# One branch to the general attention paths at the end of the program, in place of one in each of three layers

## The chip, the cores and the metric

One core of a Trainium2 chip runs the whole program. The metric is the device time of one execution in microseconds (us), taken as the median of several executions; less is better.

## The reference, cut to what matters

Four attention layers and four feed-forward layers alternate on 2048 tokens (two sequences of 1024) of 128 numbers. Behind each stands a residual addition and a layer norm:

```python
x = _layernorm(x + _L0_attn_ref(x, ...)); x = _layernorm(x + _L0_ffn_ref(x, ...))   # 8 heads of 128; experts
x = _layernorm(x + _L1_attn_ref(x, ...)); x = _layernorm(x + _L1_ffn_ref(x, ...))   # 16 heads of 64, half causal; affine norm
x = _layernorm(x + _L2_attn_ref(x, ...)); x = _layernorm(x + _L2_ffn_ref(x, ...))   # 16 heads of 8; 2 of 8 experts
x = _layernorm(x + _L3_attn_ref(x, ...)); x = _layernorm(x + _L3_ffn_ref(x, ...))   # 8 heads of 64; gate network, 2 of 8 experts
```

The attentions use a softmax over the keys. A softmax subtracts the largest score of a row before it takes exponentials, which changes nothing unless they overflow or vanish.

## The kernel before, in words

Python functions emit the program layer by layer. Each calls `add(...)` with one function per engine, and at the end every engine's functions are emitted in the order of `stages`. Engines wait for each other by semaphores only. There are five queues: TensorE (PE), VectorE (DVE), ScalarE (ACT), GpSimd (POOL) and SyncE (SP), which issues most DMAs.

Attentions 1, 2 and 3 take exponentials without subtracting the maxima ("direct" paths), and collect the sums of the softmax, or their reciprocals, in `rec_all`. `check` (line 460) looks whether all of them are in a safe range: three VectorE instructions (lines 468 to 470) count the good ones of each partition into `within`, TensorE sums the partitions by a matmul with ones (line 476), and VectorE writes `flag` (line 472). `otherwise` (line 488) then lets SyncE, TensorE, ScalarE and VectorE wait for the flag, load it into a register and branch (line 497): where a sum wasn't safe, the layer is computed again by a general path with maxima, which is emitted inside the branch. With the inputs of the measurement it is skipped. `rec_all` and `half`, the scratch of the check, are used again by later layers.

Around the three branches:

- Layer 1: the last additions to the residual `res` are at line 1341. Then come the check, the branch, and in `ffn_1` the load of affine rows (`affine_of`, line 1744), a double norm that begins with the statistics of line 299, and `post_norm` (a norm, then the transposes of line 270 and the copies of line 277).
- Layer 2: `norm_bank` (lines 2791 and 2793) normalises the outputs. Then come the check, the branch, transposes (line 270), the output projection (line 3274), additions (line 3265), and `post_norm`. The next layer's router is at line 1968.
- Layer 3: additions at line 1341, check, branch, an affine norm, `post_norm`. The next layer begins with a gate network (`ffn`), whose weights and tokens VectorE splits into high and low parts (lines 929 and 933); ScalarE's exponentials (line 1875) wait for TensorE, and also for credits (`hid_done`) that VectorE gives behind the splits.

The first feed-forward layer and the expert layers `sparse_experts` hold no branch on the flag. The last thing of the program is a norm (lines 299 to 342) and the store of the output by SyncE (line 3297). `each_turn` and a few loops emit hardware loops over pairs or groups of heads.

`going_on(name, turns, per)` gives a semaphore that several layers share and remembers how far they raise it, so that each layer waits for values above those of the layer before it; `sem(name)` gives a new one.

Of the kernel before, what the change touches and what calls it, by code (L numbers as in the profile page):

```python
# [24 lines left out]
ALU = mybir.AluOpType  # L25
# [74 lines left out]
def program(nc, d, out, only=None):  # L100
# [3 lines left out]
    with ctx:  # L104
# [5 lines left out]

        def over(name, base, column, shape, dt=F32R):


            return nc.alloc_sbuf_tensor_at(name, shape, dt, offset=place[base] + 4 * column)

        def sem(name):
            return ctx.enter_context(nc.semaphore(name))
# [39 lines left out]
        within = sb("within", [P, 2])  # L157
# [51 lines left out]
        count = {"affine": 0, "norm": 0, "turned": 0, "flag": 0}  # L209
# [278 lines left out]
        def otherwise(general):  # L488

            n, at = count["flag"], len(stages)  # L490
            general()
            inner = stages[at:]
            del stages[at:]

            def part(eng, engine, end):
                eng.wait_ge(flag_ready, n)
                with eng.If(eng.value_load(flag[:], min_val=0, max_val=1)):
                    for stage in inner:
                        if engine in stage:
                            stage[engine](eng)  # L500
                    end()

            over = shared_sem("over")

            def sync(sp):
                part(sp, "sync", lambda: sp.sem_inc(over, 1))

            def tensor(pe):
                part(pe, "tensor", lambda: pe.drain().then_inc(over, 1))

            def scalar(act):
                part(act, "scalar", lambda: act.drain().then_inc(over, 1))

            def vector(dve):
                before = dve_step.base + dve_step.n

                def clear():
                    dve.wait_ge(over, 3)
                    for x in shared_sems.values():
                        dve.sem_clear(x)  # L520

                part(dve, "vector", clear)
# [412 lines left out]
        def attention_64_direct(name, heads, masked, shared, src, places, start_res, free):  # L935
# [42 lines left out]
            x_split = sem(name + "d_x_split")  # L978
# [56 lines left out]
            def sync(sp):  # L1035

                sp.wait_ge(*free)
                sp.dma_start(stage, weights_of(0)).then_inc(stage_loaded, 16)
                if shared:
                    sp.dma_start(wv[:, 0:P + DK], d[name + "_kv"]).then_inc(w_loaded, 16)  # L1040
                else:
                    sp.dma_start(wv[:, 0:heads * DK], d[name + "_wv"]).then_inc(w_loaded, 16)
                    sp.dma_start(v_bias, d[name + "_bv"].broadcast_to((P, heads * DK))).then_inc(w_loaded, 16)
                for h in range(2):
# [3 lines left out]
                                 ).then_inc(w_loaded, 16)  # L1048
# [16 lines left out]
                def body(turn, first=False, last=False):  # L1065
                    if not last:
                        sp.wait_ge(w_ready.sem, w_ready.here(turn, 1))
                        sp.dma_start(stage, weights_of(turn + 1)).then_inc(stage_loaded, 16)
# [9 lines left out]
            def tensor(pe):  # L1078
                pe.wait_ge(w_loaded, 48 if shared else 64)
# [112 lines left out]
                for idx, bank in enumerate(first_banks):  # L1192
                    pe.wait_ge(x_split, pieces[idx][1] + 1)
# [2241 lines left out]
```

## Time and profile before

| | |
|---|---|
| three executions | 2333.57, 2339.2, 2338.4 us; median 2338.4 |
| profiled execution | 2334.54 us, its span 2332.5 us |
| busy TensorE matmul / VectorE / ScalarE / GpSimd | 1924.8 / 1393.6 / 1226.4 / 204.7 us |
| chain that ended last, by engine | PE 61%, issue 13%, DVE 12%, POOL 6%, ACT 5%, DMA 2% |
| mean granted TensorE clock | 0.908 of full speed |

The span runs from the first to the last instruction of the profiled execution. The chain is followed back from the last instruction, at each step to what released it; "issue" is time in which the engine waited for nothing that the profile shows. Busy time is an average over very different stages, so what counts here is read from the timeline around single instructions: an idle stretch stands in brackets, with the engine and line that ended it as far as the profile can tell.

### The profile page before, as it was taken

Reading aid. Unit: us, or ns where it says so; the run is one execution under the profiler, and the core shown is the slowest. Engines: PE = TensorE matmul, PEld = TensorE weight load, DVE = VectorE, ACT = ScalarE, POOL = GpSimd, SP = SyncE. Lnnn points to the kernel's source line nnn. Section 1 sums busy time; section 2 is a strip of 40 time slices with the busy share of each in tenths; the row PEclk is TensorE's granted clock in tenths of the full one; section 3 lists DMA queues with packets and bytes.
Section 4 is the critical chain, followed back from the end, with each engine's and each line's share of the span. In section 5 each row is a group of like instructions: output and inputs, shape, how many; then the busy total and the mean of one; then the engine's idle time right before and its main releaser. Section 6 shows DMA issues by size and latency. Waiting matters only on the chain.

```text
span 2332.5 us, 31141 instructions
## 1 busy us (share of the span) xinstructions
PE 1924.8 (83%) x10159; PEld 1102.3 (47%) x10159; DVE 1393.6 (60%) x3033; ACT 1226.4 (53%) x1822; POOL 204.7 (9%) x209
## 2 busy tenths in 40 slices
PE   6999999937599999999369999739828999935893
PEld 2555555526355555555222222238724555424673
DVE  3777777651776777676584452153376665666565
ACT  3555555413465556655259999623335555533442
POOL 0000000023000000000000000044400000003532
PEclk9999999958699999999679999959959999966997
DMA  9300000021100000000100000032110000020311
GB/s 225 1 1 1 1 0 0 1 96 51 50 13 22 21 21 21 19 11 19 29 1 1 1 0 1 2 124 63 48 33 10 11 20 10 19 93 20 87 43 50
DMA packets 87179, 72.26 MB, mean 31 GB/s; under 512 B 29184, under 2 KB 76048, under 8 KB 86800
## 3 DMA queue, kind: packets, MB, share of 16 engines
q1 hardware_dynamic: 80912, 57.94, 10.2%
q0 software_dynamic: 6144, 12.76, 1.7%
q8 instruction: 68, 1.11, 0.2%
q14 instruction: 55, 0.45, 0.1%
HBM read 47.81 MB, written 22.67 MB: 30 GB/s over the span
## 4 chain that ended last, share of the span: by engine, by line
PE 61%; issue 13%; DVE 12%; POOL 6%; ACT 5%; DMA 2%; SPq 0%; DVEq 0%; ACTq 0%; POOLq 0%
PE ot L1142 10%; PE s L1125 6%; PE s L683 5%; PE ot L694 5%; PE s L1127 5%; PE ot L2929 5%; PE s L2954 4%; PE mm L651 4%; POOL f_rows L2107 3%; POOL sp_outs L2114 3%; PE mm L1165 2%; ACT probs L3007 2%; DVE stats L299 1%; PE mm L671 1%; PE mm L1112 1%
## 5 line engine op out<-in xcount | busy, mean ns | idle before, releaser
L1244 ACT ACTIVATE probs<-s,zeros 128x1024 f32<-128x1024 f32 (+4 forms) x384 | 343.9, 919 | 303.6 <-PE s L1127 191.2
L1321 DVE TENSOR_TENSOR big_c<-big_c,probs 128x1024 f32<-128x1024 f32 (+4 forms) x288 | 249.9, 896 | 82.2 <-ACT probs L1244 80.5
L1142 PE MATMUL ot<-probs,big_c 128*64 128x512 f32 (+3 forms) x1280 | 296.5, 575 | 0.0
L3007 ACT ACTIVATE probs<-s,zeros 128x1024 f32<-128x1024 f32 x256 | 267.3, 1113 | 34.3 <-PE s L2954 32.6
L1125 PE MATMUL s<-a1d_q_rows,a1d_k_high 128*128 128x512 f32 (+3 forms) x384 | 157.6, 411 | 7.2 <-DVE a1d_x_lo L933 7.2
L683 PE MATMUL s<-q_ch,k_ch 128*128 128x512 f32 (+3 forms) x384 | 153.7, 500 | 0.0
L788 ACT ACTIVATE probs<-s,zeros,half 128x1024 f32<-128x1024 f32 (+7 forms) x128 | 106.7, 834 | 87.4 <-PE s L683 78.3
L2954 PE MATMUL s<-q_ch,k_ch 64*128 64x512 bf16 x512 | 142.5, 386 | 9.1 <-ACT probs L3007 7.3
L694 PE MATMUL ot<-probs 128*128 128x512 f32 (+3 forms) x384 | 148.5, 496 | 0.1
L1127 PE MATMUL s<-a1d_q_rows,a1d_k_low 128*128 128x512 f32 (+3 forms) x384 | 142.6, 371 | 0.0
L2929 PE MATMUL ot<-probs,wide_w 128*32 128x512 f32 x1024 | 137.2, 609 | 1.1 <-ACT probs L3007 0.4
L1142 PEld LDWEIGHTS ot<-probs,big_c 128*64 128x64 f32 x1280 | 74.7, 135 | 122.9 <-issue 107.0
L651 PE MATMUL mm<-wide_w,x_ch 128*128 128x384 f32 (+1 forms) x256 | 118.1, 546 | 11.1 <-ACT probs L758 9.5
L2097 POOL IOTA f_x_row<- 128x32 int32 x8 | 1.4, 203 | 1369.7 <-DVE x_tok L317 942.2
L855 DVE TENSOR_TENSOR nrm<-nrm,probs 128x896 f32<-128x896 f32 (+6 forms) x112 | 76.9, 686 | 66.3 <-ACT probs L788 66.3
L1125 PE MATMUL s<-a3d_q_rows,a3d_k_high 128*128 128x512 f32 x256 | 108.6, 424 | 6.3 <-DVE a3d_x_lo L933 5.8
L2189 PE MATMUL ot<-f_w_raw,f_hid_t 128*128 x736 | 101.0, 281 | 14.2 <-DVE f_hid_t L2363 14.2
L270 PE MATMUL mm<-const,x_tok 128*128 128x128 f32 x96 | 23.2, 423 | 107.6 <-DVE x_tok L317 97.4
L1125 PEld LDWEIGHTS s<-a1d_q_rows,a1d_k_high 128*128 128x128 f32 x384 | 73.3, 191 | 76.6 <-ACT probs L1244 31.0
L2114 POOL DMA_INDIRECT sp_outs<-f_rows_in x92 | 94.8, 1031 | 136.6 <-ACT f_rows_in L2246 121.0
L1127 PE MATMUL s<-a3d_q_rows,a3d_k_low 128*128 128x512 f32 x256 | 101.0, 395 | 0.0
L2954 PEld LDWEIGHTS s<-q_ch,k_ch 64*128 64x128 bf16 x512 | 28.2, 94 | 153.6 <-ACT probs L3007 140.1
(366 smaller groups left out, 3585.3 us busy)
## 6 DMA issues: line engine op xcount, KB each, us to landing
out_w<-rec_dram SPq DMA_DIRECT2D x48, 256.0 KB, 3.9
f_w_raw<-in_f_w SPq DMA_DIRECT2D x16, 512.0 KB, 6.5
f_rows<-zero_row SPq DMA_DIRECT2D x4, 1518.0 KB, 15.8
f_rows_in<-f_rows SPq DMA_DIRECT2D x12, 396.0 KB, 5.8
f_raw<-in_f_w SPq DMA_DIRECT2D x8, 514.0 KB, 7.6
f_rows_in<-f_rows SPq DMA_DIRECT2D x8, 330.0 KB, 5.9
nrm<-sp_outs SPq DMA_DIRECT2D x4, 512.0 KB, 4.8
nrm_ch<-sp_outs SPq DMA_DIRECT2D x4, 512.0 KB, 4.7
```

The lines of the kernel that those rows point to most:

```text
L651: nc.tensor.matmul(project_bank[:, 0:3 * D], x_ch[:, tile * P:(tile + 1) * P], wqkv[:, bass.ds((t * 2 + u // 2) * (3 * D), 3 * D)], start= ...
L683: ins = nc.tensor.matmul(dst[:, a:z], k_ch[:, b, k * P:(k + 1) * P], q_ch[:, b, a:z], start=True, stop=not own)
L694: ins = nc.tensor.matmul(ot[:, a:z], v[u][:, k, :], probs[:, k % RING, a:z], start=(k == 0), stop=(k == TB - 1 or z <= CH and k == TB // 2 ...
L1125: nc.tensor.matmul(dst[:, a:z], k_over[u][:, keys], q_rows[:, u, a:z], start=True, stop=False)
L1127: ins = nc.tensor.matmul(dst[:, a:z], k_under[u][:, keys], q_rows[:, u, a:z], start=False, stop=not own)
L1142: ins = nc.tensor.matmul(ot[h * DK:(h + 1) * DK, a:z], v[:, b, k, 0 if shared else h, :], probs[:, (2 * k + h) % RING, a:z], start=(k == 0 ...
L1244: nc.scalar.activation(probs[:, i % RING, low:T], s[h][:, low:T], ACT.Exp, bias=zeros[:], scale=scale).then_inc(exp_done.sem, 1)
L1321: nc.vector.tensor_tensor(part, part, probs[:, i % RING, low_of(k):T], ALU.add).then_inc(summed.sem, 1)
L2114: gp.indirect_dma_start(out=outs, out_offset=bass.IndirectOffsetOnAxis(ap=rows[:, g, D:D + 1].bitcast(U32), axis=0), in_=rows[:, g, 0:D], ...
L2929: ins = nc.tensor.matmul(ot[DV * h:DV * (h + 1), c * CH:(c + 1) * CH], v_one[:, b, k, h, :], probs[:, (k % 2) * G2 + h, c * CH:(c + 1) * C ...
L2954: ins = nc.tensor.matmul(s[i % 2][:, c * CH:(c + 1) * CH], k_rows[rows_of(h), b, h // 2, k * P:(k + 1) * P], q_rows[rows_of(h), b, h // 2, ...
L3007: nc.scalar.activation(probs[:, (k % 2) * G2 + h, :], s[i % 2][:], ACT.Exp, bias=zeros[:], scale=D2 ** -0.5).then_inc(exp_done.sem, 1)
```

## The change

The program is now emitted twice by `whole()`. In the first pass `otherwise` emits nothing, so no layer branches, and the checks of layers 1, 2 and 3 only count into three columns of `within`; each stands behind its layer's last `post_norm`. Ahead of the last norm `decide` sums the three columns by accumulating matmuls and writes the flag once. Behind the last norm `once_more` puts the second pass, now with every general path, into a single branch on all five engines, GpSimd too. Only if it is taken, a handshake clears the semaphores and the whole network is computed again. The store follows. TensorE gets one new wait, for the last normalised values of layer 2, where the branch stood. So that both passes have semaphores and views enough, `sem` and `over` remember what they gave out, and some semaphores of the direct attentions, the affine loads and the expert exchange are shared by `going_on`.

```diff
         def over(name, base, column, shape, dt=F32R):
+            if name not in views:
+                views[name] = alloc_over(name, base, column, shape, dt)
+            return views[name]
...
         def sem(name):
-            return ctx.enter_context(nc.semaphore(name))
+            if name not in sems:
+                sems[name] = ctx.enter_context(nc.semaphore(name))
+            return sems[name]
...
-        within = sb("within", [P, 2])
+        within = sb("within", [P, 3])
...
         def check(width):
+            n = count["flag"]
             count["flag"] += 1
-            n = count["flag"]
+            count["entries"] += P * width
             sums, good = rec_all[:, 0:width], half[:, 0:width]
 
             def vector(dve):
                 dve_step.done(dve, nc.vector.tensor_scalar(good, sums, 1.0 / SAFE, None, ALU.is_ge))
                 dve_step.done(dve, nc.vector.scalar_tensor_tensor(good, sums, SAFE, good, ALU.is_le, ALU.mult))
-                nc.vector.tensor_reduce(within[:, 0:1], good, AX.X, ALU.add).then_inc(counted, 1)
-                dve.wait_ge(counted, 2 * n)
-                nc.vector.tensor_scalar(flag[:], mm[0:1, 0:1], float(P * width), None, ALU.is_lt).then_inc(flag_ready, 1)
+                nc.vector.tensor_reduce(within[:, n:n + 1], good, AX.X, ALU.add).then_inc(counted, 1)
+
+            add(vector=vector)
+
+        def decide():
+            n, entries = count["flag"], count["entries"]
+
+            def vector(dve):
+                dve.wait_ge(counted, n + 1)
+                nc.vector.tensor_scalar(flag[:], mm[0:1, 0:1], float(entries), None, ALU.is_lt).then_inc(flag_ready, 1)
 
             def tensor(pe):
-                pe.wait_ge(counted, 2 * n - 1)
-                nc.tensor.matmul(mm[0:1, 0:1], within[:, 0:1], ones_f[:], start=True, stop=True).then_inc(counted, 1)
+                pe.wait_ge(counted, n)
+                for x in range(n):
+                    ins = nc.tensor.matmul(mm[0:1, 0:1], within[:, x:x + 1], ones_f[:], start=(x == 0), stop=(x == n - 1))
+                ins.then_inc(counted, 1)
...
         def otherwise(general):
-            n, at = count["flag"], len(stages)
+            if not again["pass"]:
+                return
...
+        def once_more(whole):
+            at = len(stages)
...
+            again["pass"] = 1
+            whole()
             inner = stages[at:]
             del stages[at:]
 
-            def part(eng, engine, end):
-                eng.wait_ge(flag_ready, n)
+            def part(eng, engine, gate):
+                eng.wait_ge(flag_ready, 1)
                 with eng.If(eng.value_load(flag[:], min_val=0, max_val=1)):
+                    gate()
                     for stage in inner:
                         if engine in stage:
                             stage[engine](eng)
-                    end()
...
-                with dve.Else():
-
-                    dve.sem_inc(dve_step.sem, dve_step.base + dve_step.n - before)
...
-            add(sync=sync, tensor=tensor, scalar=scalar, vector=vector)
+            add(sync=sync, tensor=tensor, scalar=scalar, vector=vector, pool=pool)
...
-            stage_loaded, w_loaded = sem(name + "d_stage_loaded"), sem(name + "d_w_loaded")
+            stage_loaded = going_on("direct_stage_loaded", PAIRS, 16)
+            w_loaded = going_on("direct_w_loaded", 1, 48 if shared else 64)
...
-            check(H1 * NT)
             otherwise(lambda: attention_64("a1", H1, True, False, x_ch, start_res))
...
-            check(H3 * NT)
             otherwise(lambda: attention_64("a3", H3, False, True, nrm_ch, start_res))
             affine_norm(res, res, affine[2], affine[3], plus=x_tok)
             post_norm()
+            check(H3 * NT)
...
             sparse_experts("f3", True, choose, weigh, (norm_ready, count["norm"]), gate_over)
+            if not again["pass"]:
+                decide()
             norm(res, x_tok)
...
             norm_twice(res, res, gain, shift)
             post_norm()
+            check(H1 * NT)
...
             without_maxima()
-            check(2 * TURNS * NI)
             otherwise(with_maxima)
+            add(tensor=lambda pe: pe.wait_ge(sems["a2f_o_normed"], 4 * TURNS))
             turn(o_tok, nrm_ch, loaded=True)
             add(tensor=project, vector=add_out)
             post_norm()
+            check(2 * TURNS * NI)
...
-        start()
-        for name in layers:
-            layer_of[name]()
-
+        whole()
+        n_last = count["norm"]
         stored = sem("stored")
-        n_last = count["norm"]
+        once_more(whole)
```

## Rows read from the trace of the kernel before

**Rows 1.** Chain that ended last, in order of time: start us, length us, what

```profile
1143.14 3.46 issue
...
1500.50 4.46 issue
...
2056.82 3.16 issue
```

**Rows 2.** Timeline, first flag: start us, us, engine, line, operation, count, [idle before <-releaser]

```profile
1129.85 1.14 SPq L1062 DMA_DIRECT2D out_w<-rec_dram  x2
...
1139.78 0.69 DVE L1341 TENSOR_TENSOR res<-res,mm 128x512 f32<-128x512 f32 x1 [1.02 <-PE mm L1165]
...
1141.29 0.42 DVE L470 TENSOR_REDUCE within<-half 128x1 f32<-128x256 f32 x1
...
1141.99 0.14 DVE L472 TENSOR_SCALAR flag<-mm 1x1 int32<-1x1 f32 x1 [0.28 <-PE mm L476]
1143.19 0.35 SPq L1744 DMA_DIRECT2D affine_w<-in_f_affine  x1
1146.71 3.19 DVE L299 BATCH_NORM_STATS2 stats<-res 128x6 f32<-128x128 f32 x16 [4.58 <-DMA affine_w<-in_f_affine]
```

**Rows 3.** Line 497, the three branches: duration ns min/median/max, first and last start

```profile
L497 DVEq TENSOR_LOAD <-flag x3: 316/328/556, 1142.2 to 2056.1; - x3
...
L497 PEldq COMPARE_BRANCH  x3: 3462/3670/3743, 1143.1 to 2056.8; - x3
```

**Rows 4.** Timeline, second flag and the layer after it

```profile
1498.53 0.29 DVE L2793 TENSOR_TENSOR nrm<-mm,rec_all 128x128 f32<-128x128 f32 x1
...
1504.96 3.76 PE L270 MATMUL mm<-const,nrm 128*128 128x128 f32 x16 [4.66 <-issue]
...
1531.14 0.29 DVE L1974 TENSOR_TENSOR small<-mm,route_w 128x128 f32<-128x128 f32 x1 [7.05 <-PE mm L1968]
```

**Rows 5.** Windows there: length, busy PE PEld DVE ACT POOL, PEclk, DMA, GB/s

```profile
1499.00:1500.00 1.00, 0.00 (x0) 0.00 (x0) 0.93 (x3) 0.00 (x0) 0.00 (x0) 0.51 0.00 0
1508.00:1510.00 2.00, 1.32 (x9) 0.93 (x8) 0.00 (x0) 1.07 (x2) 0.00 (x0) 0.68 0.00 0
```

**Rows 6.** Timeline, third flag

```profile
2054.06 0.69 DVE L1341 TENSOR_TENSOR res<-res,mm 128x512 f32<-128x512 f32 x1 [1.02 <-PE mm L1165]
...
2055.36 0.29 DVE L470 TENSOR_REDUCE within<-half 128x1 f32<-128x128 f32 x1
...
2060.09 3.19 DVE L299 BATCH_NORM_STATS2 stats<-res 128x6 f32<-128x128 f32 x16 [4.01 <-issue]
```

**Rows 7.** Timeline, start of the last gate network

```profile
2084.75 0.43 DVE L929 CAST f3g_w_hi<-out_w 128x512 fp32r<-128x512 f32 x1
...
2089.47 0.69 DVE L933 TENSOR_TENSOR f3g_x_lo<-x_ch,f3g_x_hi 128x512 fp32r<-128x512 f32 x1
...
2089.72 0.69 ACT L1875 ACTIVATE big_b<-s,out_w 128x512 f32<-128x512 f32 x1 [2.63 <-PE s L1845]
```

**Rows 8.** Timeline, VectorE at the start of the third attention

```profile
1186.30 0.82 DVE L2842 TENSOR_TENSOR big_b<-big_c 128x256 f32<-128x256 f32 x2 [6.37 <-ACT big_c L2891]
```

**Rows 9.** Timeline, end of the program

```profile
2300.40 2.19 PE L2189 MATMUL ot<-f_w_raw,f_hid_t 128*128 x16
...
2312.65 4.42 DVE L2372 SCALAR_TENSOR_TENSOR res<-nrm_ch,col,res 128x128 f32<-128x128 f32 x16 [11.36 <-DMA nrm_ch<-sp_outs]
...
2325.41 1.63 DVE L317 TENSOR_SCALAR x_tok<-res,mean_var,rstd 128x128 f32<-128x128 f32 x6 [0.17 <-ACT x_tok L342]
2327.07 0.38 SPq L3297 DMA_DIRECT2D out<-x_tok  x1
```

**Rows 10.** Waits of SyncE's queue: line, releaser, us in total, times, longest

```profile
SPq L104 <- DMA out<-x_tok: 4.7, 1, 4.7
```

**Rows 11.** Timeline, PE, two routers of 32 matmuls each

```profile
491.56 6.99 PE L1968 MATMUL mm<-route_w,x_ch 128*128 128x8 f32 x32 [0.68 <-ACT x_ch L277]
...
1526.74 4.29 PE L1968 MATMUL mm<-route_w,x_ch 128*128 128x8 f32 x32 [0.68 <-ACT x_ch L277]
```

More of the change, by code:

```diff
@@ L208, in program @@
         ids_ready, zero_ready = sem("ids_ready"), sem("zero_ready")
-        count = {"affine": 0, "norm": 0, "turned": 0, "flag": 0}
+        counts_at_first = {"affine": 0, "norm": 0, "turned": 0, "flag": 0, "entries": 0}
+        count = dict(counts_at_first)
+        again = {"pass": 0}
         rises_so_far = {}
@@ L488, in otherwise, with barrier, goes_on, sync @@
         def otherwise(general):
-            n, at = count["flag"], len(stages)
-            general()
+            if not again["pass"]:
+                return
+            over, cleared = shared_sem("over"), going_on("general_cleared", 1, 2)
+            def barrier(value, clear):
+                def goes_on(eng):
+                    eng.wait_ge(cleared.sem, cleared.here(0, value))
+                def sync(sp):
+                    sp.sem_inc(over, 1)
+                    goes_on(sp)
+                def tensor(pe):
+                    pe.drain().then_inc(over, 1)
+                    goes_on(pe)
+                    pe.drain()
+                def scalar(act):
+                    act.drain().then_inc(over, 1)
+                    goes_on(act)
+                    act.drain()
+                def vector(dve):
+                    dve.wait_ge(over, 3 * value)
+                    if clear:
+                        for x in shared_sems.values():
+                            dve.sem_clear(x)
+                    dve.drain().then_inc(cleared.sem, 1)
+                add(sync=sync, tensor=tensor, scalar=scalar, vector=vector)
+            barrier(1, False)
+            general()
+            barrier(2, True)
+        def once_more(whole):
+            at = len(stages)
+            begin, end = sem("begin_again"), sem("all_at_end")
+            count.update(counts_at_first)
+            dve_step.turn(0, 0, 0)
+            counted_on = [f"sparse_{x}{h}" for x in ("sent", "returned") for h in range(B)]
+            for name, x in rises_so_far.items():
+                if name not in counted_on:
+                    x[1] = 0
+            again["pass"] = 1
+            whole()
             inner = stages[at:]
             del stages[at:]
-            def part(eng, engine, end):
-                eng.wait_ge(flag_ready, n)
+            def part(eng, engine, gate):
+                eng.wait_ge(flag_ready, 1)
                 with eng.If(eng.value_load(flag[:], min_val=0, max_val=1)):
+                    gate()
                     for stage in inner:
@@ L500, in part, with gate, pool @@
                             stage[engine](eng)
-                    end()
-            over = shared_sem("over")
             def sync(sp):
-                part(sp, "sync", lambda: sp.sem_inc(over, 1))
-            def tensor(pe):
-                part(pe, "tensor", lambda: pe.drain().then_inc(over, 1))
-            def scalar(act):
-                part(act, "scalar", lambda: act.drain().then_inc(over, 1))
-            def vector(dve):
[L515 to L522, printed above, removed]
-                with dve.Else():
-                    dve.sem_inc(dve_step.sem, dve_step.base + dve_step.n - before)
-            add(sync=sync, tensor=tensor, scalar=scalar, vector=vector)
+                def gate():
+                    sp.wait_ge(end, 3)
+                    sp.sem_inc(end, 1)
+                    sp.wait_ge(begin, 1)
+                    sp.sem_inc(end, 1)
+                part(sp, "sync", gate)
+            def tensor(pe):
+                def gate():
+                    pe.drain().then_inc(end, 1)
+                    pe.wait_ge(begin, 1)
+                    pe.drain()
+                part(pe, "tensor", gate)
+            def scalar(act):
+                def gate():
+                    act.wait_ge(end, 1)
+                    act.drain().then_inc(end, 1)
+                    act.wait_ge(begin, 1)
+                    act.drain()
+                part(act, "scalar", gate)
+            def pool(gp):
+                def gate():
+                    gp.wait_ge(end, 2)
+                    gp.drain().then_inc(end, 1)
+                    gp.wait_ge(begin, 1)
+                    gp.drain()
+                part(gp, "pool", gate)
+            def vector(dve):
+                def gate():
+                    dve_step.turn(0, 0, 0)
+                    dve.wait_ge(end, 4)
+                    for name, x in sems.items():
+                        if x is not begin and name not in counted_on:
+                            dve.sem_clear(x)
+                    dve.sem_inc(begin, 1)
+                part(dve, "vector", gate)
+            add(sync=sync, tensor=tensor, scalar=scalar, vector=vector, pool=pool)
         def wait(eng, rises, turn, n):
@@ L1078, in tensor @@
             def tensor(pe):
-                pe.wait_ge(w_loaded, 48 if shared else 64)
+                pe.wait_ge(w_loaded.sem, w_loaded.here(0, 48 if shared else 64))
                 if shared:
@@ L1733, in affine_of @@
         def affine_of(name, n):
-            loaded = sem(name + "_affine_loaded")
+            loaded = going_on(f"affine_loaded{AFFINE_AT[name]}", 1, 16)
             at = AFFINE_AT[name]
@@ L3284, in attention_2, with whole @@
             post_norm()
+            check(2 * TURNS * NI)
         layer_of = {"a0": attention_0, "a1": attention_1, "a2": attention_2, "a3": attention_3,
                     "f0": ffn_0, "f1": ffn_1, "f2": ffn_2, "f3": ffn_3}
-        start()
-        for name in layers:
-            layer_of[name]()
+        def whole():
+            for x in (affine_free, tokens_split, route_loaded):
+                x.clear()
+            affine_free.update({0: 0, 4 * D: 0})
+            start()
+            for name in layers:
+                layer_of[name]()
+        whole()
+        n_last = count["norm"]
         stored = sem("stored")
-        n_last = count["norm"]
+        once_more(whole)
+        assert count["norm"] == n_last
         def store(sp):
```

40 lines of the change are left out of this document (21 added, 19 removed).

## The prediction

> **What bounds the kernel now.** I read the chain that ended last first, then the timeline around each piece of it that no instruction explains. The chain is mostly TensorE, but between layers it runs through VectorE alone, and in the attention layers 1, 2 and 3 it ends in a piece called "issue" of 3.2 to 4.5 us, in which no engine computes [rows 1]. The timeline puts each of them right behind a write of the flag [rows 2, 4, 6]. After the write every engine but GpSimd loads the flag into a register (about 0.3 to 0.6 us on VectorE) and branches past the general path. On TensorE's queue the branch itself lasts 3.5 to 3.7 us [rows 3]; on VectorE the branch record is short, and the time shows as the issue piece behind it. So the kernel stands still three times, for one decision each.
>
> **The change part by part.**
>
> *First branch (layer 1).* VectorE's last addition to the residual ends at 1139.78 + 0.69 = 1140.47, and the statistics of the next norm start at 1146.71 [rows 2]. Between them lie three instructions of the check, one matmul, the flag, the load and the branch. All of it leaves this place. Is something else late then? The statistics wait for the affine rows, whose load SyncE issues at 1143.19, behind its own branch; the row even names that load as the releaser [rows 2]. But without a branch SyncE comes to this load right after the last spread of the reciprocals, issued by 1129.85 + 1.14 = 1131.0, and for f1 the load waits for nothing. It took at most 1146.71 − 1143.19 = 3.5 us, so it lands near 1134.5, well before 1140.47. The statistics can then follow the addition: gain 6.2 us. Were the load not early but issued when the additions end, 3.5 us of it would return: lower bound 2.7.
>
> *Second branch (layer 2).* The last normalised values are written at 1498.53 + 0.29 = 1498.82, TensorE's transposes start at 1504.96 [rows 4]. The new wait on a2f_o_normed stands on TensorE alone, behind finished work; queued behind it are those same transposes. It is met as soon as the values are written: gain 6.1 us. In the old place the clock was half when the transposes began (0.51 already at 1499, 0.68 on average at 1508 to 1510) [rows 5]; they may meet another level now, see the first rival.
>
> *Third branch (layer 3).* The last addition ends at 2054.06 + 0.69 = 2054.75, the statistics start at 2060.09, with nothing but issue ahead of them [rows 6]: gain 5.3 us.
>
> *The checks that move.* Each is three VectorE instructions: from 1140.47 to 1141.29 + 0.42 = 1141.71, 1.2 us for 256 columns; from 2054.75 to 2055.36 + 0.29 = 2055.65, 0.9 us for 128 [rows 2, 6]. Behind layer 1's norm the next thing VectorE really needs comes after an idle stretch of 6.4 us [rows 8], behind layer 2's after 7.0 us spent waiting for the router [rows 4]. Both hide 1.2 us; without that cover each would cost 1.2. The third doesn't hide. Behind it VectorE splits weights and tokens of the gate network without a gap, from 2084.75 to 2089.47 + 0.69 [rows 7], and ScalarE's first exponential starts at 2089.72, 0.25 us after VectorE's last split began. The row names a matmul as the releaser, but in the code ScalarE also waits for credits that VectorE gives only behind those splits, and ScalarE had been idle for 2.6 us. So I take the whole 0.9 us as a loss; the other end is 0.
>
> *decide().* TensorE's accumulating matmuls (three columns of within) follow its last work at 2300.40 + 2.19 = 2302.6; VectorE comes to its wait at 2312.65 + 4.42 = 2317.1 [rows 9]. The wait is met by then, so what stays is one flag instruction, 0.14 us [rows 2]: loss 0.14. Behind it on VectorE stands the last norm.
>
> *The one branch.* SyncE, TensorE and GpSimd can load the flag from 2317.2 on, and the output isn't stored before 2327.07 [rows 9]: 9.8 us of cover for SyncE, against 4.6 us from flag to the next instruction at the first branch (1142.13 to 1146.71) [rows 2]. VectorE is the one engine that can't begin before the norm ends, at 2325.41 + 1.63 = 2327.04. Its 4.6 us then end near 2331.6. SyncE's output DMA is issued by 2327.45 and waited for 4.7 us [rows 9, 10], until 2332.15. So the branch fits, with only 0.5 us to spare: 0, upper bound 1 us. The Trainium skill speaks against any such branch ("Runtime: NRT & Kernel Launch", Instruction fetch mechanics): a taken branch whose target lies outside the loaded window of code has to fetch a page first, which is why unrolled code is preferred. The issue pieces agree that skipping costs microseconds. By that rule a longer jump still fetches only its page, so the long jump at the end should cost what the three short ones did.
>
> *Shared semaphores, remembered views, more code behind the end.* Same waits at other values: 0.
>
> Sum: 6.2 + 6.1 + 5.3 − 0.9 − 0.14 = 16.5 us (16.56). Bounds: 13.0 with the late affine load; 17.4 if the third check hides too. The profiled execution took 2334.54 us (its span 2332.5), which gives 2318.0. The three unprofiled runs have the median 2338.4 and the mean 2337.1, which give 2321.9 and 2320.6. Their spread of 5.6 us is a third of the gain, so I forecast between them: 2321.
>
> **The rivals.**
>
> *Clock phase.* Everything behind layer 1 comes 6 to 17 us earlier, and TensorE's clock need not rise and fall at the same instructions. Two routers of 32 matmuls took 6.99 and 4.29 us [rows 11]; the slow one lies in a stretch at half clock. If the later router and the 32 matmuls of layer 2's projection both fall to the slow side, 2 × 2.7 = 5.4 us return: 2326. The other way, the 16 transposes of 3.76 us [rows 4] could run up to twice as fast: 2319. For it: the 0.51 and 0.68 show the level changing right here [rows 5]. Against it: there is no reason for a bias, so most of this stays inside the noise.
>
> *New fetches in the loops.* The code of layers 2 and 3 now lies elsewhere, since the general paths no longer stand between. Each of the two layers jumps back in a loop. If such a jump paid what the branches paid, 3.46 us [rows 1], once in each loop, 6.9 us return: 2328; on two engines in turn, 13.8: 2335. Against it: the chain shows no piece of that length inside these layers now. The Trainium skill's rule on taken branches named above would allow it; the trace, so far, shows it only where code is skipped.
>
> *Hidden checks not hidden.* If VectorE's two idle stretches aren't slack, 2.4 us return: 2323.
>
> *Slower.* The single branch has to skip a second copy of the whole program on every engine. If the price grows with the distance, VectorE's branch sets the end. It costs from 5.1 us on (4.6 + 0.5), and the kernel is slower by 0.3% only from about 5.1 + 16.5 + 7 = 28.6 us on, six times the row: then 2346 or more. Rows 1 speak against it: three skips over different paths differ by 1.3 us only.
>
> *It does nothing.* Excluded for the branches in the first pass, since the program no longer emits them there.
>
> **How the numbers follow.** A measurement of this kernel tells about 0.3% (7 us) from no change, so faster means under 2331.4. Forecast as summed, clock noise of 2 us included: 0.70. Clock phase beyond that: 0.12. Checks not hidden: 0.04. Loop fetches: 0.09, a third of it beyond 2331.4. Branch at the end costing a few microseconds: 0.03. Slower: 0.02. The range runs from 2315 (the profiled run's 2318.0 less the faster clock case and some noise) to 2329 (the loops once). Faster 0.93, same 0.05, slower 0.02.
>
> **What would show it.** In the changed profile the additions that end layers 1 and 3 should be followed by the statistics at once, the normalised values of layer 2 by the transposes within 0.1 us, and no issue piece over 3 us should stand there. The check should stand ahead of the gate network's splits, and ScalarE's first exponential 0.9 us later relative to the norm. Line 497's successor should show one branch an engine, VectorE's after the last norm, and SyncE's wait for the output should still end the span. The prediction fails if VectorE or another engine drains after that, or if a new issue piece appears in layers 2 or 3.

## The result and the profile after

The changed kernel takes 2316.7 us (median of 4 executions, 2315.0 to 2316.9), the kernel before 2336.6 us beside it: ratio 0.9914, 95% interval 0.9896 to 0.9931. So it is faster by about 0.9%, 4.3 us under the forecast and inside the range. The profiled execution took 2316.57 us, its span 2314.7 us against 2332.5 us: 17.8 us less.

The timeline after layer 1 (columns as in [rows 2]), which answers to [rows 2]:

```profile
1130.03 1.15 SPq L1153 DMA_DIRECT2D out_w<-rec_dram  x2
1131.21 0.58 SPq L1834 DMA_DIRECT2D affine_w<-in_f_affine  x1
...
1139.88 0.69 DVE L1432 TENSOR_TENSOR res<-res,mm 128x512 f32<-128x512 f32 x1 [1.02 <-PE mm L1256]
1140.60 3.19 DVE L310 BATCH_NORM_STATS2 stats<-res 128x6 f32<-128x128 f32 x16
```

No bracket stands behind the statistics any more: they follow the addition, which ends at 1140.57, in 0.03 us, and SyncE issues the affine load 9.4 us ahead of them. The same holds behind layer 3's last addition, beside [rows 6]:

```profile
2040.85 0.69 DVE L1432 TENSOR_TENSOR res<-res,mm 128x512 f32<-128x512 f32 x1 [1.02 <-PE mm L1256]
2041.58 3.19 DVE L310 BATCH_NORM_STATS2 stats<-res 128x6 f32<-128x128 f32 x16
```

The timeline of layer 2 answers to [rows 4]:

```profile
1492.53 0.29 DVE L2886 TENSOR_TENSOR nrm<-mm,rec_all 128x128 f32<-128x128 f32 x1
...
1492.88 1.09 PE L281 MATMUL mm<-const,nrm 128*128 128x128 f32 x8 [0.73 <-DVE nrm L2886]
1494.21 1.15 PE L281 MATMUL mm<-const,nrm 128*128 128x128 f32 x8 [0.24 <-ACT nrm_ch L288]
1496.03 4.06 PE L3367 MATMUL mm<-wide_w,nrm_ch 128*128 128x128 f32 x32 [0.67 <-ACT nrm_ch L288]
...
1513.44 7.00 PE L2058 MATMUL mm<-route_w,x_ch 128*128 128x8 f32 x32 [0.67 <-ACT x_ch L288]
...
1520.47 0.29 DVE L2064 TENSOR_TENSOR small<-mm,route_w 128x128 f32<-128x128 f32 x1 [8.35 <-PE mm L2058]
```

The transposes follow 0.06 us behind the last value and run faster than the 3.76 us of [rows 4], but the router now takes 7.00 us where it took 4.29. The reason is in the windows (length, busy PE, PEld, DVE, ACT, POOL, granted clock, DMA share, GB/s), beside [rows 5]:

```profile
1498.00:1500.00 2.00, 2.00 (x17) 1.86 (x16) 1.38 (x2) 0.00 (x0) 0.00 (x0) 1.00 0.00 0
...
1504.00:1506.00 2.00, 0.00 (x0) 0.00 (x0) 1.83 (x21) 0.00 (x0) 0.00 (x0) 0.50 0.00 0
...
1516.00:1518.00 2.00, 2.00 (x11) 2.00 (x11) 0.00 (x0) 0.00 (x0) 0.00 (x0) 0.50 1.02 408
```

The granted clock no longer falls in the stall before the transposes. It falls while TensorE waits for the norm and stays at 1.2 GHz for the whole router. In the kernel before it fell in this wait as well, but was back at 2.4 GHz when the router began, and fell once more in the router's last part, at 1529.7. Windows of the kernel before:

```profile
1516.00:1518.00 2.00, 0.00 (x0) 0.00 (x0) 1.97 (x16) 0.00 (x0) 0.00 (x0) 0.52 0.00 0
...
1526.80:1529.60 2.80, 2.80 (x26) 2.80 (x26) 0.00 (x0) 0.00 (x0) 0.00 (x0) 1.00 1.03 411
1529.80:1531.00 1.20, 1.20 (x7) 1.14 (x6) 0.00 (x0) 0.00 (x0) 0.00 (x0) 0.50 1.00 410
```

The start of the gate network and the end of the program answer to [rows 7] and [rows 9]:

```profile
2066.24 0.23 DVE L480 TENSOR_SCALAR half<-rec_all 128x128 f32<-128x128 f32 x1
...
2067.03 0.42 DVE L1019 CAST f3g_w_hi<-out_w 128x512 fp32r<-128x512 f32 x1
...
2071.98 0.69 ACT L1965 ACTIVATE big_b<-s,out_w 128x512 f32<-128x512 f32 x1 [3.18 <-DVEq L1974]
...
2297.83 0.15 DVE L493 TENSOR_SCALAR flag<-mm 1x1 int32<-1x1 f32 x1
2297.90 3.17 DVE L310 BATCH_NORM_STATS2 stats<-res 128x6 f32<-128x128 f32 x16
...
2306.18 1.63 DVE L328 TENSOR_SCALAR x_tok<-res,mean_var,rstd 128x128 f32<-128x128 f32 x6 [0.16 <-ACT x_tok L353]
2307.84 0.39 SPq L3399 DMA_DIRECT2D out<-x_tok  x1
```

The branch itself is line 567 now, one an engine, and line 104 closes the program (columns as in [rows 3]):

```profile
L567 PEldq COMPARE_BRANCH  x1: 3890/3890/3890, 2298.7 to 2298.7; - x1
...
L567 DVEq TENSOR_LOAD <-flag x1: 557/557/557, 2307.9 to 2307.9; - x1
...
L567 DVEq COMPARE_BRANCH  x1: 63/63/63, 2308.8 to 2308.8; - x1
```

```profile
L104 SPq DRAIN  x1: 13/13/13, 2313.4 to 2313.4; - x1
L104 DVEq DRAIN  x1: 65/65/65, 2314.4 to 2314.4; - x1
```

SyncE has the output stored and drains at 2313.4. VectorE branches at 2308.8, reaches its drain only at 2314.4, and the program ends on it: the end of the program became 1.4 us longer.

Stage by stage, from the milestones of the two traces (us; a stage ends where the next begins):

| stage | before | after | difference |
|---|---|---|---|
| start to layer 1's last addition | 1140.47 | 1140.57 | +0.10 |
| to the statistics (first branch) | 6.24 | 0.03 | −6.21 |
| to layer 2's last normalised value | 352.11 | 352.22 | +0.11 |
| to the transposes (second branch) | 6.14 | 0.06 | −6.08 |
| to VectorE behind the router | 26.18 | 27.59 | +1.41 |
| to layer 2's final statistics | 170.26 | 169.50 | −0.76 |
| to layer 3's last addition | 353.35 | 351.57 | −1.78 |
| to the statistics (third branch) | 5.34 | 0.04 | −5.30 |
| to the gate's first split (third check) | 24.66 | 25.45 | +0.79 |
| to the selection of experts | 32.43 | 32.37 | −0.06 |
| to the final statistics | 199.92 | 198.50 | −1.42 |
| to the end of the span | 15.4 | 16.8 | +1.4 |

The sum is −17.8. The three branches gave 17.6 us; what follows asks what in them cost so much, and where the rest came from.

### The profile page after: what moved, and what is told of

The parts are those of the page before. It is cut to its first block, busy times and chain, and to the rows that moved or that the text cites. A ratio compares the mean times of both kernels' runs of the same rounds, so it can differ in the third digit from the quotient of the medians.

```text
span 2314.7 us, 31110 instructions
## 1 busy us (share of the span) xinstructions
PE 1923.7 (83%) x10159; PEld 1101.8 (48%) x10159; DVE 1392.9 (60%) x3031; ACT 1225.2 (53%) x1822; POOL 201.5 (9%) x209
## 4 chain that ended last, share of the span: by engine, by line
PE 60%; issue 13%; DVE 13%; POOL 6%; ACT 5%; DMA 2%; SPq 0%; ACTq 0%; DVEq 0%; POOLq 0%
PE ot L1233 10%; PE s L1216 6%; PE s L773 5%; PE ot L784 5%; PE s L1218 5%; PE ot L3022 5%; PE s L3047 4%; PE mm L741 4%; POOL f_rows L2197 3%; POOL sp_outs L2204 3%; PE mm L1256 2%; ACT probs L3100 2%; DVE stats L310 1%; PE mm L761 1%; PE mm L796 1%
```

## The experiments

Theory: the gain is the three stalls, each made of a check with its flag, a load of the flag, and a jump whose target has to be fetched. Rivals: the checks are the cost, or the load, or the clock. Medians taken on different chips or at different times differ by a few us (the kernel before: 2333.2 to 2336.7), so each is compared with the kernel before beside it, and small terms are read from stage lengths within one trace.

**The stalls taken apart.** Three kernels made from the one before. All three leave the general paths out and give TensorE the changed kernel's wait for layer 2's values. The first keeps checks, flags and waits, but SyncE doesn't wait, so that layer 1's affine load is issued early:

```diff
-            def part(eng, engine, end):
+            def waits(eng):
                 eng.wait_ge(flag_ready, n)
-                with eng.If(eng.value_load(flag[:], min_val=0, max_val=1)):
...
-            add(sync=sync, tensor=tensor, scalar=scalar, vector=vector)
...
+            add(tensor=waits, scalar=waits, vector=waits)
```

> The kernel before with its three checks, their matmuls, flags and the engines' waits for the flags in place, but without the loads of the flag and the three branches (the general paths are left out); SyncE doesn't wait, so it issues layer 1's affine load early. Theory (the stalls are load, jump and what follows the jump): layer 1 gains 4.5 us, layer 2 4.7 us, layer 3 4.0 us, so 2336.6 - 13.2 = 2323.4 us, with 1.5 us either way for what the clock makes of shifted matmuls. Rival A (the checks and the flag's round trip are the cost): within 1 us of 2336.6 us. Rival B (the gain of the change is the clock at other places): under 5 us gained, and not at the three branches.

The second adds the load of the flag, with SyncE waiting and loading again, so that the affine load is late as before. The third adds the branch, over one instruction:

```diff
+                eng.value_load(flag[:], min_val=0, max_val=1)
...
+            add(sync=waits, tensor=waits, scalar=waits, vector=waits)
```

> The kernel before with checks, flags, waits and each engine's load of the flag into a register, but without the three branches (the general paths are left out). It splits the stall. Theory (the jump costs, the load little): layers 2 and 3 lose only a load of 0.3 to 0.6 us each against the kernel whose loads are gone too, so they gain about 4.1 and 3.5 us on the kernel before; in layer 1 SyncE issues the affine load some 0.5 us earlier than before, and if that load ends the wait there, layer 1 gains 0.5 us, if the jump does, up to 4 us: 2324.8 to 2328.5 us. Rival (reading the flag from SBUF is what stalls): within 2 us of 2336.6 us.

```diff
-                eng.value_load(flag[:], min_val=0, max_val=1)
+                with eng.If(eng.value_load(flag[:], min_val=0, max_val=1)):
+                    eng.sem_inc(over, 1)
```

> The kernel before with its three branches, but each over one single instruction in place of a general path (the general paths are left out). Theory (a taken branch is slow because its target lies outside of the code that the engine has at hand): with the target one instruction away layers 2 and 3 stay within 0.7 us of the kernel that only loads the flag (TensorE's wait after layer 2's flag 0.9 us, not 4.7; layer 3's last addition to statistics 2.0 us, not 5.3), 2327 to 2330 us. Rival (a taken branch costs its 3.3 to 3.8 us however short): 4.7 and 5.3 us as in the kernel before, 2334.5 us.

Measured: 2321.3 us without load and branch (ratio to the kernel before 0.9936, interval 0.9917 to 0.9956), 2328.6 us with the load (0.9972, 0.9961 to 0.9984), 2326.8 us with the short branch (0.9970, 0.9958 to 0.9982). The first gains 13.2 us on the kernel before beside it, as expected; the other two lie 0.1 us above and 0.2 us below their ranges. The gap at each branch, from the end of the last addition (layers 1 and 3) or value (layer 2) to what follows:

| kernel | layer 1 | layer 2 | layer 3 |
|---|---|---|---|
| before | 6.24 | 6.14 | 5.34 |
| branch over one instruction | 5.60 | 2.65 | 2.23 |
| load, no branch | 5.62 | 2.38 | 2.03 |
| neither | 1.70 | 1.73 | 1.37 |
| changed | 0.03 | 0.06 | 0.04 |

In layers 2 and 3 the steps read off: check and flag 1.67 and 1.33 us, load 0.65 and 0.66, a branch in itself 0.27 and 0.20, and a branch over a general path 3.5 and 3.1 more. All three theories hold: the largest part is a target out of reach, neither the jump in itself nor the load. The branch's own line in the kernel with the short branch (columns as in [rows 3]), against 3462 to 3743 ns in [rows 3]:

```profile
L499 PEldq COMPARE_BRANCH  x3: 207/207/208, 1142.7 to 2053.0; - x3
```

The queues say what the time is spent on. Packets of DMA queues from 1498 to 1508 us in the kernel before (queue, kind: packets, MB, share of 16 engines), then in the one with the short branch:

```profile
q8 instruction: 2, 0.03, 1.5%
q14 instruction: 4, 0.03, 1.0%
```

```profile
q14 instruction: 1, 0.01, 0.3%
```

Six packets of code are loaded at the skip, and one in the same stretch where the target lies next door. Over the whole execution the kernel before loads 123 (68 and 55 on the two queues), the short branch and no branch 108 each, the changed kernel 117. The Trainium skill ("Runtime: NRT & Kernel Launch", Instruction fetch mechanics) says just this: a sequencer fetches code through its own DMA queue, and a taken branch out of the loaded pages waits for it. The traces agree, with 3.1 to 3.5 us for it here.

Layer 1 is different: with the load of the flag and no branch, 5.6 us stay, and the affine load, still issued behind SyncE's wait, ends them:

```profile
1147.39 3.19 DVE L304 BATCH_NORM_STATS2 stats<-res 128x6 f32<-128x128 f32 x16 [3.96 <-DMA affine_w<-in_f_affine]
```

That leads to the next pair.

**The affine load, each way.** In the kernel before, only the load moved ahead of SyncE's first branch; in the changed kernel, only the load held back:

```diff
+            early.append(len(stages))
             otherwise(lambda: attention_64("a1", H1, True, False, x_ch, start_res))
...
+            if name == "f1":
+                stages.insert(early[0], {"sync": sync})
+                add(vector=vector)
```

> The kernel before with one edit: SyncE issues the load of layer 1's affine rows ahead of its first branch, where it comes in the changed kernel; all three branches stay. Theory (in layer 1 two things end within half a microsecond of each other, the affine load and VectorE's load of the flag, jump and refill, so that taking one of them away gives next to nothing): from VectorE's flag to the statistics 4.0 to 4.5 us instead of 4.6 us, 2333 to 2334.5 us. Rival (in layer 1 only the affine load counted, since it is named as the releaser): the statistics follow 0.7 us behind the flag, 3.9 us gained, about 2330.5 us.

```diff
+                if last:
+                    sp.wait_ge(added[0], last)
                 sp.dma_start(rows, ...)
```

> The changed kernel with one wait more: SyncE issues the load of layer 1's affine rows only when the last addition of layer 1's attention is done. Theory (part of what the change gains in layer 1 is that this load moved under the last additions, so that both the jump and the load had to go): the statistics wait for the load, 3.3 to 3.6 us by the 3.5 us from issue to statistics in the kernel before, so about 2320.1 us. Rival (only the jump counted; the load lands under the statistics): 2316.7 us, within 0.5 us.

Measured: early in the kernel before, 2335.3 us (ratio 0.9998, 0.9988 to 1.0007), so nothing, where a gain of up to 0.6 us in layer 1 was expected: the gap there is 6.49 us, against 6.24; late in the changed kernel, 2320.4 us (0.9935, 0.9914 to 0.9955). The statistics of layer 1 in the first and in the second:

```profile
1148.08 2.03 DVE L299 BATCH_NORM_STATS2 stats<-res 128x6 f32<-128x128 f32 x10 [4.82 <-issue]
```

```profile
1142.83 3.19 DVE L310 BATCH_NORM_STATS2 stats<-res 128x6 f32<-128x128 f32 x16 [2.98 <-DMA affine_w<-in_f_affine]
```

With the load early, VectorE's own jump ends the wait, 4.82 us behind the flag; in [rows 2] the load was named with 4.58. So both were on the path and ended almost together, and only a change that takes away both gains the 6.2 us. Of the 3.5 us priced for a late load (3.3 to 3.6 expected), 2.98 came back.

**The third check.** It moves into a wait of VectorE in the last expert layer:

```diff
-            check(H3 * NT)
+            check(H3 * NT, late=True)
...
+                if name == "f3":
+                    later.pop(0)(dve)
                 split_in(0)
```

> The changed kernel with the third check, layer 3's, moved from behind layer 3's norm into a stretch of the last expert layer in which VectorE waits 16.5 us for ScalarE. Theory (the third check is on the path, since ScalarE's part of the gate waits for VectorE, which the check delays): the gate's first split starts 0.79 us earlier after layer 3's statistics, 24.66 us as in the kernel before in place of 25.45 us, and the end comes as much earlier, 2315.8 us. Rival (the check hides there too and the 0.79 us come from elsewhere): 25.45 us stays, 2316.6 us.

From layer 3's statistics to the gate's first split it is 24.66 us (2041.45 to 2066.11), as in the kernel before, against 25.45 in the changed one: 0.79 us, as expected. The whole time, 2318.2 us (0.9932, 0.9918 to 0.9945; 2315.8 expected), can't show so little.

**The end.** First without the branch and the second pass:

```diff
-        once_more(whole)
```

> The changed kernel without the branch at its end and without the second pass behind it (the general paths are left out). Theory (the end is set by VectorE, which drains about 5.5 us after its jump, while SyncE's store of the result is done 1.2 us earlier): the span falls by 1.1 to 1.4 us, to about 2315.4 us, and SyncE's last wait at the end goes from 1.3 us back to 0.2 us. Rival (the store ends last and the jump hides under it): no change, 2316.6 us, and the 1.4 us between store and end lies elsewhere.

Measured 2315.4 us (0.991, 0.989 to 0.993). From final statistics to the end it is 15.4 us in place of 16.8, and SyncE's last wait is 0.2 us again. The branch costs 1.4 us, all of it VectorE's. Why 5.5 us for this jump, where it took 3.2 us at the third branch? One edit holds the store until VectorE has passed:

```diff
+        behind = ctx.enter_context(nc.semaphore("behind_branch"))
...
+        add(vector=lambda dve: dve.sem_inc(behind, 1))
...
-            sp.wait_ge(norm_ready, n_last)
+            sp.wait_ge(behind, 1)
```

> The changed kernel with the output's store held until VectorE has passed the branch at the end, so that nothing is transferred beside VectorE's jump. It asks why that jump took 5.5 us (2308.9 to 2314.4) where VectorE's jumps past a general path took 3.2 us (layer 3) and 3.8 us (layer 1). Theory A (the store beside it slows the jump): 3.2 to 3.9 us from VectorE's branch to the store's issue, and from final statistics to the end of the span 9.9 + 1.1 + 3.5 + 5.5 = 20.0 us. Theory B (the longer way costs it, or this place does): 5.5 us again, 22.0 us from final statistics to the end. Either way the whole takes longer than the changed kernel, by 3.2 or 5.2 us: 2320 or 2322 us.

VectorE's branch and the mark behind it:

```profile
L567 DVEq COMPARE_BRANCH  x1: 63/63/63, 2311.4 to 2311.4; - x1
```

```profile
L3397 DVEq EVENT_SEMAPHORE  x1: 21/21/21, 2314.3 to 2314.3; - x1
```

2.8 us in place of 5.5 (5.5 to 5.6 in every profile with the changed kernel's end), over the same distance. So the store beside it slowed the jump, not the way that it jumps, and 19.2 us from final statistics to the end, nearer to 20.0 than to 22.0, decide for theory A. The packets of code show how. The last one ahead of VectorE's next instruction starts at 2312.55 in the changed kernel, 3.8 us behind the branch, just as the store's last packet ends (2312.56). With the store held back it starts 1.0 us behind the branch (2311.41 to 2312.39). From its start to VectorE's next instruction it is 1.8 and 1.9 us. The whole, 2320.8 us, is longer as expected, since the store now comes later.

If so, the jump should be hidden elsewhere. VectorE's branch moves ahead of the last sum:

```diff
-                combine(1)
+                if leave:
+                    tail.append(combine)
+                else:
+                    combine(1)
...
-                part(dve, "vector", gate)
+                part(dve, "vector", late_gate)
+                with dve.Else():
+                    last()
```

> The changed kernel with VectorE's branch put ahead of the last expert layer's final sum, where VectorE waits 11.3 us for a transfer; the sum and the last norm stand on both sides of the branch; the other engines branch at the end as before. Theory (the end is late by VectorE's jump alone): the jump hides in the wait, final statistics to end of span take 15.4 us as in the kernels without a branch at the end, in place of 16.8 us: 2315.2 us. Rival (every engine's jump at the end counts, TensorE's and ScalarE's too): 16.8 us stays, 2316.6 us. A second rival: the jump doesn't hide and stands before the sum, 2318 us or more.

From final statistics to the end it is 15.5 us: the jump is hidden. But the time doesn't fall (2316.2 us; 0.9928, 0.9914 to 0.9942). VectorE's last sum shows why:

```profile
2285.56 0.15 DVE L494 TENSOR_SCALAR flag<-mm 1x1 int32<-1x1 f32 x1 [1.55 <-PE mm L499]
2296.16 4.41 DVE L2476 SCALAR_TENSOR_TENSOR res<-nrm_ch,col,res 128x128 f32<-128x128 f32 x16 [10.46 <-DMA nrm_ch<-sp_outs]
```

With 1.55, 0.15 and 10.46 the wait for the rows is 12.2 us where it was 11.3; in the thirteen other profiles it is 11.25 to 11.37. The flag came earlier, so other engines jumped beside those transfers: seven packets of code were loaded from 2284 to 2296 us. 0.9 of the 1.3 us went back. That the other engines' jumps did it is tested below.

**The clock at the router.** Transposes of a constant fill TensorE's wait for the norm:

```diff
+            def keep_warm(pe):
+                for x in range(56):
+                    nc.tensor.transpose(s0[:, x % 4 * P:(x % 4 + 1) * P], const[:, 0:P], ident)
```

> The changed kernel with 56 more transposes of a constant into a free PSUM bank, on TensorE alone, in the 8.7 us in which it waits for the norm after layer 2. Theory (the router after layer 2 ran 7.00 us instead of 4.29 us because the granted clock had fallen to 0.50 in that wait): the granted clock stays at 1.00, the 16 transposes take 2.8 us or less instead of 3.98 us, the router 3.4 to 4.3 us, together 3.4 to 4.8 us less: 2311.8 to 2313.2 us. Rival (the router is slowed by the 400 GB/s of transfers beside it, or by what follows on VectorE): the router stays near 7 us and the time at 2316.6 us.

They took 6.28 us, less than the wait, and the clock fell all the same, only later:

```profile
1508.00:1510.00 2.00, 0.81 (x5) 0.57 (x6) 1.71 (x8) 1.93 (x5) 0.00 (x0) 1.00 0.00 0
1510.00:1512.00 2.00, 1.40 (x9) 1.19 (x9) 1.90 (x8) 1.44 (x4) 0.69 (x4) 0.78 0.00 0
1512.00:1514.00 2.00, 1.32 (x7) 0.92 (x5) 0.41 (x1) 1.17 (x2) 0.00 (x0) 0.50 0.88 260
```

The first eight of the norm's transposes took 1.43 us, but the next eight waited for normalised tokens and ran as the clock fell. All sixteen took 3.96 us, against 3.98, so the router started no earlier, and it took 7.00 us again; 2317.0 us (0.9928, 0.9914 to 0.9942). A miss: 2311.8 to 2313.2 us was expected. The numbers are those of the rival, but they don't show its cause, the transfers of some 400 GB/s beside the router, as the clock was 0.50 there too.

**All together, and the changed kernel again.** The last kernel takes the third check's move, VectorE's early branch with the other engines' branch held behind the sum, and 78 transposes in place of 56, enough for the whole wait:

```diff
-                for x in range(56):
+                for x in range(78):
...
-                eng.wait_ge(flag_ready, 1)
+                eng.wait_ge(flag_ready, 1 if engine == "vector" else 2)
...
+                    tail[0](1)
+                    dve.sem_inc(flag_ready, 1)
```

> The changed kernel with the third check in VectorE's wait in the last expert layer, VectorE's branch ahead of the last expert layer's final sum, the other engines' branch only behind that sum, and 78 more transposes of a constant that fill TensorE's whole wait for the norm after layer 2. Theory: the check gives 0.8 us; the end takes 15.4 us from final statistics on instead of 16.8; and with the other engines' jumps behind the last transfers, VectorE's wait for these is 11.3 us again in all, not 12.2 us as with all jumps beside them; the clock holds longer, and the router after layer 2 takes 4 to 7 us. Together 2.2 us or more: 2312 to 2314.5 us. Rival 1 (VectorE's own jump beside the transfers delays them): the wait stays 12.2 us and the end brings only half a microsecond. Rival 2 (the filled wait doesn't keep the clock): the router stays at 7.0 us, as it did with 56 transposes.

> The changed kernel as it is, once more. Every theory: 2316.7 us. What it is to tell: how far stages whose code is the same in all runs differ from one execution to the next. If the router's 7.00 us belong to the changed kernel, they come again; if the clock's phase is drawn anew in each execution, 4.3 to 7.0 us may come, and the sum from layer 2's norm to the router's end lies between 26.4 and 27.7 us either way.

The router in the combined kernel, and the clock beside it:

```profile
1514.65 3.76 PE L2077 MATMUL mm<-route_w,x_ch 128*128 128x8 f32 x32 [0.68 <-ACT x_ch L289]
```

```profile
1516.00:1518.00 2.00, 2.00 (x20) 2.00 (x20) 0.00 (x0) 0.00 (x0) 0.00 (x0) 1.00 1.05 367
```

At the full clock, with 367 GB/s beside it, it takes 3.76 us: the clock made it slow, not the transfers. The windows of the kernel before say the same within one router: 26 matmuls in 2.80 us at 1.00 with 411 GB/s, then 7 in 1.20 us at 0.50 with 410 GB/s. From layer 2's last value to VectorE behind the router it is now 24.6 us, against 27.7. VectorE's wait for the rows is 11.3 us again (2279.76 to 2291.04), with two packets of code beside them, so it was the other engines' jumps, not VectorE's, that had delayed them; from final statistics to the end it is 15.5. The changed kernel again: 7.00 us for the router, 16.8 us for the end, 2318.5 us.

The combined kernel's median is 2316.3 us (0.9914, 0.9900 to 0.9927, to the kernel before; 2312 to 2314.5 expected) against 2318.5 us (0.9925, 0.9912 to 0.9939) for the changed one on the same chip. The stages above make 0.8, 1.3 and 3.1 us, 5.2 in all. The profiled executions differ by 4.6 us (2312.97 and 2317.57), the medians by only 2.2, and the intervals to the kernel before overlap. All five executions of the combined kernel (2313.0 to 2316.8) lie below all five of the changed one (2317.4 to 2320.4), so on this chip it is the faster of the two, by how much is open.

## Why the prediction was right, and where it missed

*The three branches.* Priced at 6.2, 6.1 and 5.3 us, they gave 6.21, 6.08 and 5.30. The reasons hold too. The prediction asked what would be late next in layer 1 and found the affine load; the pair on that load shows that this was the step that mattered, since either cause alone would have kept nearly all of the wait. Its bound for a late load was a little too hard: 3.0 us return, not 3.5.

*The checks that move.* Two are hidden, as written: VectorE waits 5.56 us in the third attention's start still, where [rows 8] had 6.37, and 8.35 us behind the second check. The third was priced at 0.9 us and took 0.79, and the reason was right against the releaser that [rows 7] names: the row after names VectorE's credits (L1974).

*decide().* 0.14 us priced; from the flag to the statistics it is 2297.83 to 2297.90, 0.07.

*The one branch: the step that failed.* "So the branch fits, with only 0.5 us to spare: 0, upper bound 1 us." It cost 1.4 us, outside the bound. VectorE's way past the branch was priced by the first branch, 4.6 us from flag to next instruction; at the end it took 6.6 us (2307.81, the end of the norm, to the drain at 2314.4). The row used came from a place where only the affine load, 0.13 MB, ran beside the jump; here the store, 1 MB, ran beside it, and the jump alone went from 2.8 to 5.5 us. The prediction counted the store as cover and did not ask what the store does to what it covers. It named the sign to look for, an engine that drains after SyncE's wait, and this is what the trace shows. That a longer jump should cost no more holds nearly: 3890 ns on TensorE past the whole second copy, 3462 to 3743 past a general path [rows 3], and 2.8 us on VectorE with the store held back.

*The clock.* Held for unbiased noise, it had a direction. In the five profiled kernels that keep the flags in place, with or without branches, the clock had fallen when layer 2's transposes began (3.76 to 3.81 us for the 16), and the router took 4.3 to 5.1 us. With the stalls gone and no transposes added, it held through them in six of seven, and the router took 7.0 us each time (4.68 in the seventh, where the clock fell as the transposes began). In all twelve it fell in the norm behind. In the five with flags and in the seventh it was back ahead of the router, in the other six it wasn't; what brings it back no run here shows. The first rival was right in its mechanism for one of its two stages: the router's stage lost 2.6 us, the transposes' stage won 1.3, and 0.1 lies between (net 1.41).

*New fetches in the loops.* None: in the chain from 430 to 1500 and from 1700 to 2070 us, which takes in the loops of layers 1 to 3, the longest piece "issue" lasts 2.1 us.

*The sum.* The terms as measured give 6.21 + 6.08 + 5.30 − 0.79 − 0.07 − 1.40 − 1.41 = 13.9 us, the profiled difference is 17.8. The other 3.9 us fell in stages whose code is the same, and such stages scatter by as much. To layer 3's last addition the kernel before took 353.35 us in its profiled execution, and every other kernel 350.5 to 351.6, those with all branches in place too. To layer 2's final statistics the changed kernel took 169.50 us and, run again, 170.88, where the kernel before took 170.26. To the final statistics it took 198.50 us, and the kernel with the store held back, which differs only behind them, 200.8. So it is partly luck that 17.8 us came so near to the 16.5 forecast: the end and the clock took 1.4 us each that the sum didn't have, and the scatter gave back more. The forecast of 2321 also stood on the median and mean of three executions spread over 5.6 us; from the profiled execution alone the same sum gave 2318.0, nearer to the 2316.7 measured.

## What to carry to other kernels

A branch past skipped code costs each engine some 3 us here, because code has to be loaded, and not because it jumps; with few instructions between branch and target it costs 0.2. So one decision late and off the path beats several on it, but place it where neither the jump nor the transfers beside it are what ends last. And when a row names one releaser, ask what else was due within half a microsecond: here the load and the jump hid each other, and removing one alone gave 0.6 us at most.

## What the runs showed of the hardware that was not expected

- Loading of code and other transfers slow each other: VectorE's jump took 5.5 us beside a 1 MB store at some 290 GB/s, its code coming only as the store ended, and 2.8 us without it; the other engines' jumps beside the last row transfers delayed these by 0.9 us.
- TensorE's clock fell after added work too: with TensorE busy until 1506.5 us it was 0.78 in the window from 1510 and 0.50 from 1512, although transposes had begun again at 1509.1. With the wait filled to its end 1.00 held until 1518.2, 0.2 us before the router's end (one profile each).
- The clock in the router did not go by how busy TensorE was: in the changed kernel it stayed at 0.50 with 2.00 of 2.00 us busy from 1514 to 1520, 7.00 us in place of 3.76, and in the kernel before it fell at 1529.7 with TensorE busy without a gap since 1526.8.
